# Delta-rule layer: the order of late projections, block products and convolutions

### What is the reference?

```python
def _L1_attn_ref(hidden_states, qkv_w, g_w, b_w, gk_w, conv_w, out_norm_w, o_w):
    qkv = x @ qkv_w.T                         # B=2 per core, S=256, HID=256 -> 24 tiles of 128
    qkv = _causal_dwconv_silu(qkv, conv_w)    # 4 taps along S, then silu
    q, k, v = jnp.split(qkv, [H * DK, H * DK + HKV * DK], axis=-1)   # H=16, HKV=4, DK=128
    q = _l2norm(q) * DK ** (-0.5)
    k = _l2norm(k)
    alpha = jnp.exp(jax.nn.log_sigmoid(x @ gk_w.T) / NORMALIZER)
    beta = jax.nn.sigmoid(x @ b_w.T)

    def step(Sstate, inp):
        q_t, k_t, v_t, a_t, b_t = inp
        Sstate = Sstate * a_t[..., None, None]
        v_pred = jnp.einsum('bhk,bhkv->bhv', k_t, Sstate)
        delta = (v_t - v_pred) * b_t[..., None]
        Sstate = Sstate + jnp.einsum('bhk,bhv->bhkv', k_t, delta)
        return (Sstate, jnp.einsum('bhk,bhkv->bhv', q_t, Sstate))
    ...
    o = o * jax.lax.rsqrt(jnp.mean(o * o, axis=-1, keepdims=True) + EPS) * out_norm_w
    o = o * jax.nn.silu(g)                    # g = x @ g_w.T
    return o.reshape(B, S, H * DV) @ o_w.T
```

### Which lines change?

In the loop, TensorE's projection of the late tile moves behind `block128` of the next unit and the next `decays`. ScalarE scales the tile (`conv_start`) near the start of the next unit instead of at the end of its own. VectorE's three taps stay in the next unit; tap 0 now comes behind `gate_output`, tap 1 ahead of the output's copy, and tap 2 ahead of `transpose_u32`. Ahead of the loop, the sixth pair (`convolve_pair(5)`) is convolved ahead of the inverse instead of behind it, its silu ahead of the gates, and the seventh and eighth pair are projected behind gates 0 and 5, and scaled behind gates 1 and 6.

```diff
@@ TensorE, ahead of the loop
         for n in range(n_units):
-            if n == 3:
+            if n == 1:
                 project_pair(6)
+            elif n == 6:
+                project_pair(7)
             open_gate(n)
-        project_pair(7)
@@ TensorE, in the loop
             if f < n_units:
                 join64(f)
+            if f < n_units:
+                block128(f)
+            if f + 1 < n_units:
+                decays(f + 1)
             if LATE_TILE + n < len(TILES):
...
                 project(LATE_TILE + n)
-            if f < n_units:
-                block128(f)
-            if f + 1 < n_units:
-                decays(f + 1)
@@ ScalarE, ahead of the loop
-        conv_start_pair(6)
+        conv_silu_pair(5)
         for n in range(n_units):
             open_gate(n)
-        conv_silu_pair(5)
-        conv_start_pair(7)
+            if n == 1:
+                conv_start_pair(6)
+            elif n == 6:
+                conv_start_pair(7)
         q_squares(0)
@@ ScalarE, in the loop
                 masked_decays(n + 2)
+            if n and LATE_TILE + n - 1 < len(TILES):
+                conv_start(LATE_TILE + n - 1)
...
-            if LATE_TILE + n < len(TILES):
-                conv_start(LATE_TILE + n)
@@ VectorE, ahead of the loop
         convolve_pair(4)
+        convolve_pair(5)
...
-        convolve_pair(5)
         convolve_pair(6)
         convolve_pair(7)
@@ VectorE, in the loop
-            late_tap(taps_of, 0)
             if n:
                 gate_output(n - 1)
+            late_tap(taps_of, 0)
...
                 blocks64(f)
+            late_tap(taps_of, 1)
...
-            late_tap(taps_of, 1)
             if f < n_units:
                 rows64(f)
+            late_tap(taps_of, 2)
             if f + 1 < n_units:
                 transpose_u32(f + 1)
-            late_tap(taps_of, 2)
```

### Where does the old version spend its time?

How to read it: one execution, slowest core, us unless ns; L and a number is a source line. 1 busy time by engine, 2 the same in 40 slices (tenths; PEclk the granted TensorE clock), 3 DMA queues, 4 the chain that set the end, 5 groups by cost and what they waited for, 6 DMA issues and landing times.

```text
span 564.9 us, 10292 instructions; the slowest of 8 cores (555.8 to 564.9 us)
## 1 busy us (share of the span) xinstructions
PE 471.3 (83%) x3626; PEld 319.7 (57%) x3634; DVE 367.1 (65%) x895; ACT 300.0 (53%) x859; POOL 94.4 (17%) x107
## 2 busy tenths in 40 slices
PE   3688799898999697488988787777977989997997
PEld 1346567575899455243435454555645667766564
DVE  3689697897567766859985625566435667666312
ACT  0336695993464068754335734466534767845210
POOL 3100000004251202100002221022220242432100
PEclk9869999999999699888989976899868999999999
DMA  6972498200000000030020000000000000000001
GB/s 154 243 161 76 138 340 253 64 2 1 1 1 2 2 1 10 14 80 0 1 92 7 6 5 2 6 6 5 6 1 5 6 7 10 1 2 1 1 0 38
DMA packets 30514, 24.72 MB, mean 44 GB/s; under 512 B 18560, under 2 KB 28928, under 8 KB 29440
## 3 DMA queue, kind: packets, MB, share of 16 engines
q1 hardware_dynamic: 27568, 21.72, 14.2%
q10 hardware_dynamic: 2896, 2.34, 1.5%
HBM read 20.53 MB, written 2.82 MB: 41 GB/s over the span
## 4 chain that ended last, share of the span: by engine, by line
PE 33%; DVE 19%; issue 7%; ACT 3%; POOL 2%; DMA 1%; SPq 0%; DVEq 0%; ACTq 0%; POOLq 0%
DVE delta_work L1922 6%; DVE delta_work L2104 5%; PE bank L1635 5%; PE bank L1427 5%; PE psum_scores L2277 3%; PE bank L397 2%; PE bank L1510 2%; PE bank L1657 2%; PE bank L2285 2%; PE psum_scores L1456 2%; DVE delta_work L2013 2%; DVE delta_work L1966 1%; PE psum_scores L1443 1%; POOL delta_work L1387 1%; DMA delta_work<-scratch_kk 1%
## 5 line engine op out<-in xcount | busy, mean ns | idle before, releaser
L1427 PE MATMUL bank<-delta_work,qkv_w 128*128 128x512 f32 x64 | 41.4, 785 | 25.7 <-DVE delta_work L1922 25.7
L1417 POOL TENSOR_TENSOR delta_work<-delta_work,neg_half 128x4 f32<-128x4 f32 x16 | 16.1, 1008 | 154.5 <-DVE delta_work L2188 154.5
L1767 ACT ACTIVATE g_incl<-incl,g_parts 128x128 fp32r<-128x128 f32 x128 | 38.9, 389 | 0.0
L1635 PE MATMUL bank<-o_w,delta_work 128*128 128x256 f32 x128 | 36.5, 437 | 1.1 <-ACT delta_work L1866 0.8
L1922 DVE SCALAR_TENSOR_TENSOR delta_work<-bank,conv_w,delta_work 128x506 f32<-128x506 f32 (+2 forms) x48 | 35.3, 738 | 2.5 <-ACT delta_work L1736 2.3
L1427 PEld LDWEIGHTS bank<-delta_work,qkv_w 128*128 128x128 f32 x64 | 13.8, 231 | 40.2 <-DVE delta_work L1922 27.5
L1954 DVE TENSOR_TENSOR delta_work<-psum_scores,delta_work 128x512 f32<-128x512 f32 x16 | 11.1, 691 | 35.8 <-PE psum_scores L1456 35.7
L612 POOL TENSOR_TENSOR rounded_work<-gate_up,rounded_work 128x512 fp32r<-128x512 f32 x9 | 11.5, 1287 | 129.3 <-ACT rounded_work L597 129.3
L1635 PEld LDWEIGHTS bank<-o_w,delta_work 128*128 128x128 f32 x128 | 28.6, 226 | 7.2 <-ACT delta_work L1886 1.0
L1519 PE MATMUL bank<-g_w,delta_work 128*128 128x512 f32 x64 | 29.7, 625 | 3.5 <-ACT delta_work L1796 2.7
L1736 ACT ACTIVATE delta_work<-bank,conv_w 128x512 f32<-128x512 f32 x16 | 11.0, 687 | 38.1 <-PE bank L1427 38.0
(11 more groups left out here) (311 smaller groups left out, 1182.0 us busy)
## 6 DMA issues: line engine op xcount, KB each, us to landing
qkv_w<-in_qkv_wT SPq DMA_DIRECT2D x1, 3072.0 KB, 23.3
gate_up<-in_gate_up SPq DMA_DIRECT2D x1, 2304.0 KB, 11.5
lut_index_bf<-scratch_index SPq DMA_DIRECT2D x12, 172.0 KB, 5.5
g_w<-in_g_wT SPq DMA_DIRECT2D x1, 2048.0 KB, 25.1
o_w<-in_o_wT SPq DMA_DIRECT2D x1, 2048.0 KB, 14.1
lut_index_bf<-scratch_index SPq DMA_DIRECT2D x12, 128.0 KB, 3.0
down<-in_down SPq DMA_DIRECT2D x1, 1152.0 KB, 15.6
delta_work<-scratch_kk SPq DMA_DIRECT2D x4, 256.0 KB, 4.5
```

The costliest lines, as they stand in the source:

```text
L1427: mm = pe.matmul(tile_bank(j), C["qkv_w"][:, k, TILES[j] * P:(TILES[j] + 1) * P], xnT[:, k, :], start=(k == 0), stop=(k == KD - 1))
L1635: mm = pe.matmul(banks[4][:, 0:D], o_gatedT[:, r, :], C["o_w"][:, DREP * g + r, :], start=(r == 0), stop=(r == DREP - 1))
L1767: last = act.activation(g_incl[:, part, r, :], C["incl"], ACT.Copy, scale=g_parts[:, part, b, c, h:h + 1].bitcast(F32))
```

### How long did it take before?

| | |
|---|---|
| time, median of 2 runs | 572.49 us (566.99 to 577.98) |
| the profiled execution's own time | 566.71 us |
| its span, slowest core (core 2) | 564.9 us |
| spans of the 8 cores | 555.8 to 564.9 us |
| TensorE busy | 471.3 us (83%) |
| VectorE busy | 367.1 us (65%) |
| ScalarE busy | 300.0 us (53%) |
| GpSimd busy | 94.4 us (17%) |
| granted TensorE clock, core 2 | 0.923 of full speed |
| projection of tiles (line 1427, into banks 3 and 4), 64 matmuls | 41.4 us busy, 25.7 us idle before them for taps (line 1922) |

### What happened to the run time?

New time over old: 0.9605, so faster.

| | before | after |
|---|---|---|
| time, median | 572.2 us (10 runs, 564.99 to 577.98) | 545.93 us (11 runs, 541.62 to 552.14) |
| slowest core of the profiled execution | 564.9 us | 543.8 us |
| medians of the two dies | 560.9 and 562.8 us | 535.2 and 535.0 us |
| TensorE busy, slowest core | 471.3 us | 463.7 us |
| VectorE busy, slowest core | 367.1 us | 368.2 us |

The ratio is 0.9605, 95% interval 0.955 to 0.9661: the kernel is 4% faster, 22.6 us of 572.2. The forecast was 544 us, in a range of 533 to 557.

The account below looks back on a forecast made before the run. The prediction took TensorE to decide in the delta loop. Its terms, 12.8 us, perhaps 1, 10 and about 3.2, were summed to 27 us saved; it forecast 544 us, range 533 to 557.

Parts of the forecast that it names:

- The four terms: Predicted savings: 12.8 us from seven loop stops, perhaps 1 in the first unit, 10 from the clock, about 3.2 before the loop.
- Each stop was to shrink by 1.83 us: Delta loop: TensorE starts the block product once rows are ready, finding taps done later; 1.83 us a unit, 12.8 in seven.
- The clock was to give back 10 us: Delta loop: with the long stop halved, about three units' worth of low-clock loss returns, 10 us; the least certain term.
- The 3.4 us: Loop units: TensorE busy 15.34 us at granted clock 0.76 against 11.92 at 0.99, a difference of 3.4 us.
- Ahead of the loop a net 3.2 us was to be gained: Around the inverse: six taps (3.9 us) and a 2.29 us scaling wait vanish, less a later inverse start; net about 3.2.
- the inverse starts later: Ahead of the loop: the sixth pair waits for the second scaling, so the inverse starts about 252.0 instead of 249.06 us.
- The way to a slower kernel: Inverse and loop: later inverse, new stop for rows, two more low-clock units; about 575 us; chance 0.04 of over 2% slower.

### Why was the prediction right?

The main cause: in the loop, TensorE stopped once per unit for the last convolution tap of a late tile (one of the eight tiles that are projected inside the loop), and these stops kept its granted clock low in the nine units from the first to the tenth 128-block product. The change shortened them. That stretch went from 144.1 to 115.8 us (median of the cores). On core 0, 11.1 us of it is idle that is gone (27.3 to 16.2 us) and 16.3 us the same matmuls at a clock of 0.97 instead of 0.87. With the old order kept and the stops filled with useless matmuls, the clock alone took the kernel from 573.21 to 550.57 us (ratio 0.9618). The forecast of 544 us (measured 545.93) had the mechanism right. That it came within 2 us is partly luck: three of its terms were off in size and one stretch was left out, and these errors offset each other in part. The four terms add up to 27.0 us, which from 572.49 gives 545.5 and not 544.

- **Each stop was to shrink by 1.83 us, 12.8 us in seven, and 1 us to go in the first unit.** Right in kind, a little too large: seven stops of 23.6 us for the tap became eight of 13.0 us for the rows that VectorE copies for the block product, and idle fell by 11.1 us, not 13.8. With TensorE's order changed alone the kernel took 548.85 us, so this reordering is enough for nearly all of the gain.
- **The clock was to give back 10 us, three units' worth at 3.4 us.** This term was mis-sized. Compared core by core, five cores got back 13 to 19 us of busy time (16.3 on core 0), the other three 8 to 12; the kernel's time is that of the slowest, so 10 was near what the time shows and far from what most cores do. The 3.4 us compared two stretches that don't hold quite the same matmuls (97 and 93). The term was also tied too loosely to the stops: moving only VectorE's taps and ScalarE's scalings shortened the stops by up to a microsecond each, from 3.63 to 2.63 us at most, and gave 553.14 us, two thirds of it on core 0 by the clock (9.5 us of busy time, 4.7 of idle). The Trainium skill, "TensorE: Matmul & The Clock Gate", part 1, says that the clock gate follows how busy TensorE has been recently, with 1.2 and 2.4 GHz as its levels. The traces here agree: with only the taps and scalings moved, the same four matmuls of a late projection take 1.99 us in one unit and 3.57 in another, and with the stops of the old order filled the granted clock is 1.00 instead of 0.87.
- **Ahead of the loop a net 3.2 us was to be gained.** Measured 2.2 us to the first block product; with this part changed alone the kernel took 568.8 us against 573.21, inside the measurement's uncertainty (ratio 0.9919 to 1.0013). That the inverse starts later was foreseen (3.0 us, measured about 2.5), but a step was left out: with the eighth pair projected sooner, TensorE idles 1.69 and 3.76 us ahead of the first joins and does them at a granted clock of 0.50, in 5.9 us instead of 3.5.
- **Nothing was said of the units behind the late tiles.** The six units from the tenth to the sixteenth block product take 67.1 us instead of 64.9, at a granted clock of 0.95 (core 0), where the kernel before had 1.00. That takes 2.3 us back. On core 0 the low clock comes right behind two of the stops ahead of the block product, of 1.79 and 1.13 us (0.62 from 415.91 to 420.44 us and from 439.59 to 444.13). Whether these stops are its cause was not tried.
- **The way to a slower kernel, through a new stop that lowers the clock**, did not come: the new stop is there, up to 1.90 us for the rows, but it is half as long as the old one. Three cores were granted less behind it in some units (0.88 to 0.92 over the nine units, against 0.97 on the five others), and the slowest core is one of them; with the new stop filled too, all cores had 0.97 or more.

Summed over the medians: -2.2 - 28.3 + 2.3 = -28.2 us for a typical core; the median of the eight spans fell by 27.2 us (562.4 to 535.2). The slowest core of the profiled executions lost 21.1 us (564.9 to 543.8), the median time 26.3 us (572.2 to 545.9), and the ratio of 0.9605 makes it 22.6 us. Against the last of these, the sum of 27 us was 4 us too large.

### What carries over to other kernels?

Where TensorE decides and stops once per unit, price the stop twice: the idle, and what the following matmuls lose to a low clock (here 11.1 and 16.3 us on core 0). Compare the busy time of units at both clocks before counting instructions. To see how much is the clock, fill the stop with matmuls of no use that fit in it. Put work whose operands are ready into the stop, and put the operation that another engine waits for ahead of operations that nobody awaits yet.

### What did the runs show of the hardware?

- Eight bf16 matmuls of no use per unit, 1.90 us in a stop of 3.6, made the kernel faster by 3.8% (573.21 to 550.57 us, ratio 0.9618, 0.9512 to 0.9724).
- A little off each stop moved the clock a lot: with stops of 2.63 us at most instead of 3.63 the stretch's clock was 0.93 instead of 0.87.
- The same program with the same stops got different clocks on different cores of one execution: idle of 16.2 us and 115.8 us in all at 0.97 on core 0, and 126.7 us at 0.88 on core 4. Why these cores differ stays open.
